# Macaron block with routed experts: expert numbers loaded into registers two slots at a time in place of sixteen

## The chip, the cores and the metric

One core of one Trainium2 chip. The metric is the device time of one execution in microseconds (us); of the kernel before there are three runs and one profiled execution.

## The reference, cut to what matters

The block adds half of a feed-forward layer, a linear attention, and half of the same feed-forward layer again to 4096 rows of 128 numbers. Each feed-forward layer holds an attention and a mixture of eight experts, of which every row uses one:

```python
idx = jnp.argmax(xf @ Wg.T, axis=-1)
for e in range(E):                       # E = 8, D = 128, DF = 512
    m = (idx == e)[:, None].astype(xf.dtype)
    h = jax.nn.relu(xf @ W1[e] + b1[e])
    out = out + m * (h @ W2[e] + b2[e])
z = _layer_norm(y + out, g2, be2)
...
x = x + 0.5 * _L0_ffn_ref(_layernorm(x), ...)
x = x + _L0_attn_ref(_layernorm(x), ...)
x = x + 0.5 * _L0_ffn_ref(_layernorm(x), ...)
```

## The kernel before, in words

The program is one block with six phases in order: load, attention, experts, linear attention, attention, experts. The change touches the two experts phases only; both run the same code (`experts_phase`).

The attention phase sorts the rows by expert into DRAM and computes 39 slots of 128 rows. A slot belongs to one expert, and which one is known only at run time: `w["expert"]` holds the 39 numbers, written by VectorE at L592. `w["base"]` holds the first row of each slot and is read by SyncE's queue, 13 values at a time (L852); the change leaves that alone.

For each slot t, the experts phase does this:

- SyncE loads the slot's rows (L862).
- TensorE transposes them (`turn`, L920), and ScalarE copies the result (`turned`, L890). ScalarE also copies the slot's first weights out of the eight experts' (`weights`, L885).
- TensorE makes the product up (`up`, L928: four matmuls, eight passes in the trace).
- VectorE adds the first bias (`bias`, L955), and ScalarE applies relu (`relu`, L896).
- TensorE makes the product down (`down`, L937 and L939: one pass and eight).
- VectorE adds the second bias (`add`, L964) and normalises: `statistics` L971, `aggregate` L978, `centre` L983, `finish` L991. The logarithm and the scale between them are ScalarE's (L901, L906).
- GpSimd scatters the rows back (L869).

Each engine's order is written out by hand. Step i of an engine runs each of its stages for slot i minus the stage's lag:

```python
# ScalarE
unrolled(act, [(logarithm, 8), (relu, 5), (scale, 8), (weights, 2), (turned, 2)], SLOTS, experts)
# TensorE
unrolled(pe, [(turn, 1), (up, 2), (down, 4)], SLOTS, experts)
# VectorE
unrolled(dve, [(centre, 5), (statistics, 4), (finish, 5), (aggregate, 4), (bias, 1), (add, 3)], SLOTS, experts)
```

Three engines need expert numbers as register values, for addresses: ScalarE for `weights` (lag 2), TensorE for `down` (lag 4), VectorE for `bias` and `add` (lags 1 and 3). `Experts.load`, called by `unrolled` ahead of a step's stages, issues one register load (TENSOR_LOAD, L122) on that engine's own instruction stream. Before the change it is called at steps 0, 16 and 32. By the lags and the limits in the code these loads hold 14, 16 and 9 values on ScalarE, 12, 16 and 11 on TensorE, and 15, 18 and 10 on VectorE, which reads again those that its larger lag still needs. The multiplication of the number for an address is a register instruction at each use (FUSED_REGOPS in the trace) in both versions.

Ahead of its first slot TensorE runs 20 matmuls that only keep it busy (L99).

Of the kernel before, what the change touches and what calls it, by code (L numbers as in the profile page):

```python
# [23 lines left out]
SLOTS = NT + E - 1  # L24
REGION = N + P
TAILS = 2 * E - 1
LOADED_AT_ONCE = 16
SPARE = TAILS * P
ROW = 2 * D + 4
EPS_LN, EPS_LA = 1e-5, 1e-6  # L30
# [34 lines left out]
def unrolled(engine, stages, count, experts):  # L65
# [4 lines left out]
    for i in range(count + depth):  # L70
        if i % LOADED_AT_ONCE == 0:
            experts.load(i, LOADED_AT_ONCE)
        for stage, lag in stages:
# [38 lines left out]
class Experts:  # L112


    def __init__(self, nc, w, engine, lags):
        self.nc, self.w, self.engine, self.lags = nc, w, engine, lags

    def load(self, i, n):
        lo, hi = max(i - max(self.lags), 0), min(i + n - min(self.lags), SLOTS)
        if lo >= hi:  # L120
            return
        _, values = self.nc.values_load_multi_w_load_instructions(  # L122
            self.w["expert"][0:1, lo:hi], engines=[self.engine], min_val=0, max_val=E - 1,
            skip_runtime_bounds_check_because="an expert is a sum of E - 1 values that are 0 or 1")
        self.of_slot = dict(zip(range(lo, hi), values))

    def of(self, t):
        return self.of_slot[t]
# [1360 lines left out]
```

## Time and profile before

| what | us |
|---|---|
| median of 3 runs (lowest, highest) | 568.19 (567.53, 569.22) |
| the profiled execution: its own time | 567.83 |
| the profiled execution: span of the trace | 566.0 |
| busy in the span: TensorE matmul, VectorE, ScalarE, GpSimd | 474.5, 441.7, 360.6, 300.8 |
| first experts phase, from the start of product down of slot 0 to that of slot 35 | 121.9 to 201.1 |
| second experts phase, the same | 472.3 to 552.8 |

In the trace an engine's name with a q behind it (ACTq, DVEq, PEldq) is the stream of instructions that its sequencer handles itself: register loads, register arithmetic, waits. They don't count as busy. PE is the matmul, PEld the weight load that goes ahead of it. A row of the timeline has start and duration in us, engine, line, operation, names, shape and count, and in brackets the engine's idle time before it with what ended it; "issue" means that the profile shows no semaphore behind the wait.

### The profile page before, as it was taken

What the parts mean: (1) busy time and instruction counts of PE and PEld (TensorE: products, weight loads), DVE (VectorE), ACT (ScalarE), POOL (GpSimd) and SP (SyncE); (2) the same over time, 40 slices, a digit from 0 to 9 for tenths busy, and PEclk for the clock granted to TensorE, in tenths of its full rate; (3) what the DMA queues carried; (4) which work ended last, traced back from release to release, by engine and by line L of the source; (5) the groups of instructions that cost most, each with busy time, mean ns of one, the idle gap of its engine ahead of it and who ended that gap; (6) DMA issues with size and microseconds to landing.
All of it is one profiled execution on the core that took longest, in us unless ns stands there. A gap on an engine that the chain in (4) does not pass through costs nothing.

```text
span 566.0 us, 14012 instructions
## 1 busy us (share of the span) xinstructions
PE 474.5 (84%) x3576; PEld 376.3 (66%) x3576; DVE 441.7 (78%) x1467; ACT 360.6 (64%) x1139; POOL 300.8 (53%) x306
## 2 busy tenths in 40 slices
PE   5599986499799955899999999889998658979994
PEld 4477664399699853465655666547766448979994
DVE  6989996338487874699999999889998435758786
ACT  5367756258587854777667776547775508668883
POOL 1413765704244453899888899423366551424444
PEclk9899999599989996999999999989999669989998
DMA  9800112553233015000000000000012155313301
GB/s 284 352 5 11 59 55 79 163 163 98 61 85 98 30 43 148 2 2 1 1 2 2 2 1 1 2 1 2 30 50 76 68 165 153 101 57 87 90 30 39
DMA packets 27037, 38.17 MB, mean 67 GB/s; under 512 B 4192, under 2 KB 22624, under 8 KB 26432
## 3 DMA queue, kind: packets, MB, share of 16 engines
q1 hardware_dynamic: 20560, 21.58, 12.8%
q0 software_dynamic: 5568, 13.64, 6.9%
q10 hardware_dynamic: 832, 2.05, 1.4%
q8 instruction: 32, 0.52, 0.4%
q14 instruction: 45, 0.37, 0.2%
HBM read 23.63 MB, written 16.69 MB: 71 GB/s over the span
## 4 chain that ended last, share of the span: by engine, by line
PE 45%; DVE 23%; issue 14%; ACT 9%; DMA 3%; POOL 2%; ACTq 2%; DVEq 2%; POOLq 0%; SPq 0%
PE e_h L928 9%; PE e_o L939 9%; DVE a_prod L427 5%; PE la_bank_qkv L1315 3%; PE la_bank_sumB L1306 2%; PE la_bank_sumA L1306 2%; PE la_bank_sumC L1306 2%; DVE la_prod L1104 2%; DVE e_hb L955 2%; DVE a_stats L492 2%; ACT a_n L614 2%; PE la_bank_cross L1342 2%; DVE a_ranked L520 2%; ACTq L122 2%; DVE a_weighted L475 1%
## 5 line engine op out<-in xcount | busy, mean ns | idle before, releaser
L405 POOL DMA_INDIRECT rows_sorted<-w_rows,a_where x64 | 61.9, 967 | 54.6 <-DVE a_where L555 39.6
L928 PE MATMUL e_h<-e_yT,e_w 128*128 128x128 f32 x624 | 85.3, 281 | 4.9 <-DVE e_hb L955 4.9
L939 PE MATMUL e_o<-w_w,e_hT 128*128 x624 | 84.9, 281 | 0.0
L928 PEld LDWEIGHTS e_h<-e_yT,e_w 128*128 128x128 f32 x624 | 77.9, 196 | 5.8 <-issue 5.8
L939 PEld LDWEIGHTS e_o<-w_w,e_hT 128*128 128x128 f32 x624 | 78.3, 197 | 0.0
L1189 POOL TENSOR_TENSOR la_kv<-la_relu,w_values 128x1152 f32<-128x1152 f32 x32 | 69.5, 2173 | 7.7 <-ACT la_relu L1258 7.7
L869 POOL DMA_INDIRECT out<-e_out,e_rows x39 | 37.4, 958 | 62.9 <-DVE e_out L991 59.6
L955 DVE TENSOR_TENSOR e_hb<-e_h,w_late 128x512 f32<-128x512 f32 x78 | 53.9, 691 | 21.6 <-PE e_h L928 21.4
L869 POOL DMA_INDIRECT rows_x<-e_out,e_rows x39 | 37.2, 954 | 62.0 <-DVE e_out L991 61.1
L885 ACT ACTIVATE e_w<-w_w 128x512 f32 x78 | 48.1, 616 | 13.9 <-issue 12.5
L896 ACT ACTIVATE e_hT<-e_hb 128x512 f32<-128x512 f32 x78 | 48.6, 623 | 5.3 <-DVE e_hb L955 3.0
L890 ACT ACTIVATE e_yT<-e_turn,w_early 128x128 f32<-128x128 f32 x78 | 35.3, 452 | 22.1 <-PE e_turn L920 20.5
L991 DVE SCALAR_TENSOR_TENSOR e_out<-e_zg,e_rstd,e_rows 128x128 f32<-128x128 f32 x78 | 27.3, 350 | 25.7 <-ACT e_rstd L906 21.3
L389 POOL TENSOR_TENSOR w_rows<-a_n,w_wide 128x512 f32<-128x512 f32 x16 | 20.4, 1276 | 50.4 <-ACT a_n L614 50.2
L427 DVE SCALAR_TENSOR_TENSOR a_prod<-a_bank,w_early,a_qT 128x512 f32<-128x512 f32 x64 | 43.5, 741 | 2.6 <-PE a_bank L718 2.4
L1115 DVE TENSOR_REDUCE la_sums<-la_prod 128x144 f32<-128x1152 f32 x32 | 43.3, 1353 | 0.3
L475 DVE TENSOR_TENSOR a_weighted<-a_bank,a_att 128x512 f32<-128x512 f32 x64 | 42.1, 681 | 1.6 <-PE a_bank L726 1.5
L775 PE MATMUL a_bank<-w_const,a_weighted 128*128 128x128 f32 x256 | 36.0, 281 | 4.6 <-DVE a_weighted L475 4.6
L775 PEld LDWEIGHTS a_bank<-w_const,a_weighted 128*128 128x128 f32 x256 | 29.6, 143 | 13.9 <-DVE a_weighted L475 6.8
L1171 POOL TENSOR_TENSOR la_rs<-la_qk,w_const 128x128 f32<-128x128 f32 x64 | 32.6, 531 | 9.3 <-ACT la_qk L1232 9.2
L901 ACT ACTIVATE e_log<-e_moments,w_eps 128x1 f32<-128x1 f32 x78 | 22.3, 285 | 22.9 <-DVE e_moments L978 13.0
L983 DVE SCALAR_TENSOR_TENSOR e_zg<-e_a,e_moments,w_g2h 128x128 f32<-128x128 f32 x78 | 26.8, 343 | 11.4 <-issue 11.4
(155 smaller groups left out, 1214.9 us busy)
## 6 DMA issues: line engine op xcount, KB each, us to landing
e_rows<-rows_sorted SPq DMA_DIRECT2D x78, 130.0 KB, 2.2
w_w<-in_w SPq DMA_DIRECT2D x2, 2048.0 KB, 12.8
w_rows<-in_x SPq DMA_DIRECT2D x8, 256.0 KB, 5.4
w_rows<-rows_x SPq DMA_DIRECT2D x7, 256.0 KB, 4.5
rows_sorted<-in_tails ACTq DMA_DIRECT2D x8, 130.0 KB, 3.8
rows_sorted<-in_tails SPq DMA_DIRECT2D x8, 130.0 KB, 4.2
rows_sorted<-w_rows,a_where POOLq DMA_INDIRECT x64
rows_sorted<-in_tails SPq DMA_DIRECT2D x1, 910.0 KB, 5.6
```

Of the source, the lines that this page charges most:

```text
L405: pool.indirect_dma_start(dram["sorted"], bass.IndirectOffsetOnAxis(ap=where[:, j * S + s:j * S + s + 1], axis=0), rows[:, s, j, :], None) ...
L427: dve.scalar_tensor_tensor(prod[u][:, s * SB:(s + 1) * SB].rearrange("p (t b) -> p t b", t=S), pk[:, :].rearrange("p (t b) -> p t b", t=S) ...
L475: dve.tensor_tensor(weighted[:, s * SB:(s + 1) * SB].rearrange("p (g d) -> p g d", d=HD1), pv[:, :].rearrange("p (g d) -> p g d", d=HD1), ...
L775: last = pe.matmul(pO[:, s * P:(s + 1) * P], weighted[:, s * SB + t * P:s * SB + (t + 1) * P], ident, is_transpose=True, start=(t == 0), s ...
L869: pool.indirect_dma_start(dst, bass.IndirectOffsetOnAxis(ap=row[:, 2 * D:2 * D + 1].bitcast(I32), axis=0), out[u][:, :], None).then_inc(se ...
L885: act.activation(w1[u % 2][:, :], w["w1"][:, bass.ds(e * DF, DF)], ACT.Copy).then_inc(sem["w1"], 1)
L896: act.activation(hT[u % 2][:, :], hb[u % 2][:, :], ACT.Relu).then_inc(sem["hT"], 1)
L928: last = pe.matmul(pH[u % 2][:, k * P:(k + 1) * P], w1[u % 2][:, k * P:(k + 1) * P], yT[u % 4][:, :], start=True, stop=True)
L939: last = pe.matmul(pO[u % 2][:, 0:D], hT[u % 2][:, k * P:(k + 1) * P], w["w2"][:, bass.ds(e * DF + k * D, D)], start=False, stop=(k == NC ...
L955: dve.tensor_tensor(hb[u % 2][:, :].rearrange("p (k b) -> p k b", k=NC), pH[u % 2][:, :].rearrange("p (k b) -> p k b", k=NC), bcast_last(w ...
L1115: dve.tensor_reduce(sums[t % 2][:, :], prod[t % 2][:, :].rearrange("p (g d) -> p g d", d=HD2), AX.X, ALU.add)\
L1189: pool.tensor_tensor(kv[t % 4][:, :].rearrange("p (h m d) -> p h m d", m=HM, d=HD2), k.unsqueeze(2).to_broadcast(size), bcast_last(values[ ...
```

## The change

`LOADED_AT_ONCE` goes from 16 to 2, so `unrolled` calls `Experts.load` at every even step. A load now begins at the first slot not yet loaded, and the values of slots that a stage still needs are kept in a dictionary from the loads before. ScalarE, TensorE and VectorE issue 20 loads each in a phase, in place of 3. All hold two values, but for one of a single value on each engine. VectorE no longer reads any number twice.

```diff
-LOADED_AT_ONCE = 16
+LOADED_AT_ONCE = 2
...
         self.nc, self.w, self.engine, self.lags = nc, w, engine, lags
+        self.of_slot, self.loaded = {}, 0
 
     def load(self, i, n):
-        lo, hi = max(i - max(self.lags), 0), min(i + n - min(self.lags), SLOTS)
+
+        lo, hi = self.loaded, min(i + n - min(self.lags), SLOTS)
         if lo >= hi:
             return
         _, values = self.nc.values_load_multi_w_load_instructions(
             self.w["expert"][0:1, lo:hi], engines=[self.engine], min_val=0, max_val=E - 1,
             skip_runtime_bounds_check_because="an expert is a sum of E - 1 values that are 0 or 1")
-        self.of_slot = dict(zip(range(lo, hi), values))
+        self.of_slot = {t: self.of_slot[t] for t in range(max(i - max(self.lags), 0), lo)}
+        self.of_slot.update(zip(range(lo, hi), values))
+        self.loaded = hi
```

## Rows read from the trace of the kernel before

**Rows 1.** Timeline of the first experts phase: slot 0's product down, then one step.

```profile
121.94 0.27 PE L937 MATMUL e_o<-w_const,e_yT 128*128 128x128 f32 x1
...
139.66 0.28 ACT L901 ACTIVATE e_log<-e_moments,w_eps 128x1 f32<-128x1 f32 x1
139.84 0.62 ACT L896 ACTIVATE e_hT<-e_hb 128x512 f32<-128x512 f32 x1
139.99 0.27 PE L937 MATMUL e_o<-w_const,e_yT 128*128 128x128 f32 x1
140.36 0.19 ACT L906 ACTIVATE e_rstd<-e_log 128x1 f32<-128x1 f32 x1
140.45 0.62 ACT L885 ACTIVATE e_w<-w_w 128x512 f32 x1
140.59 0.35 DVE L991 SCALAR_TENSOR_TENSOR e_out<-e_zg,e_rstd,e_rows 128x128 f32<-128x128 f32 x1 [0.26 <-ACT e_rstd L906]
140.88 0.14 PEld L920 LDWEIGHTS e_turn<-w_const,e_rows 128*128 128x128 f32 x1
140.98 0.69 DVE L955 TENSOR_TENSOR e_hb<-e_h,w_late 128x512 f32<-128x512 f32 x1
141.30 0.46 ACT L890 ACTIVATE e_yT<-e_turn,w_early 128x128 f32<-128x128 f32 x1 [0.23 <-PE e_turn L920]
141.79 0.34 DVE L983 SCALAR_TENSOR_TENSOR e_zg<-e_a,e_moments,w_g2h 128x128 f32<-128x128 f32 x1
```

**Rows 2.** Timeline around the register loads of step 16, first phase.

```profile
144.98 0.30 ACT L901 ACTIVATE e_log<-e_moments,w_eps 128x1 f32<-128x1 f32 x1 [3.22 <-issue]
...
150.07 0.69 DVE L955 TENSOR_TENSOR e_hb<-e_h,w_late 128x512 f32<-128x512 f32 x1
...
154.61 0.35 DVE L983 SCALAR_TENSOR_TENSOR e_zg<-e_a,e_moments,w_g2h 128x128 f32<-128x128 f32 x1 [3.65 <-issue]
...
156.36 0.35 PE L928 MATMUL e_h<-e_yT,e_w 128*128 128x128 f32 x1 [2.20 <-DVE e_hb L955]
```

**Rows 3.** Stretch: length, busy and count of PE, PEld, DVE, ACT, POOL, granted clock, DMA.

```profile
144.00:160.00 16.00, 11.43 (x85) 10.90 (x84) 9.85 (x33) 10.60 (x29) 5.25 (x6) 0.90 0.22 63
```

**Rows 4.** Product down (L937), slots 0 to 35, each phase: ns min/median/max, first and last start.

```profile
L937 PE MATMUL e_o<-w_const,e_yT x36: 272/272/421, 121.9 to 201.1; 128*128 128x128 f32 x36
...
L937 PE MATMUL e_o<-w_const,e_yT x36: 272/273/421, 472.3 to 552.8; 128*128 128x128 f32 x36
```

**Rows 5.** Register loads: ns min/median/max, first and last start; steps 16, 32, then others.

```profile
L122 ACTq TENSOR_LOAD <-w_expert x1: 3572/3572/3572, 141.3 to 141.3; - x1
L122 PEldq TENSOR_LOAD <-w_expert x1: 1122/1122/1122, 146.5 to 146.5; - x1
L122 DVEq TENSOR_LOAD <-w_expert x1: 4181/4181/4181, 150.3 to 150.3; - x1
...
L122 ACTq TENSOR_LOAD <-w_expert x1: 2082/2082/2082, 180.3 to 180.3; - x1
L122 PEldq TENSOR_LOAD <-w_expert x1: 1331/1331/1331, 183.9 to 183.9; - x1
L122 DVEq TENSOR_LOAD <-w_expert x1: 2410/2410/2410, 187.8 to 187.8; - x1
...
L367 ACTq TENSOR_LOAD <-w_tail x1: 517/517/517, 106.3 to 106.3; - x1
...
L852 SPq TENSOR_LOAD <-w_base x2: 1361/2021/2681, 109.7 to 121.8; - x2
```

**Rows 6.** Product down's register instructions between 140.0 and 141.3.

```profile
L939 PEldq FUSED_REGOPS  x4: 46/46/46, 140.5 to 140.9; - x4
```

**Rows 7.** VectorE's last operation of a slot (L991), eight slots before the first phase's end.

```profile
L991 DVE SCALAR_TENSOR_TENSOR e_out<-e_zg,e_rstd,e_rows x8: 332/352/353, 190.8 to 204.0; 128x128 f32<-128x128 f32 x8
```

**Rows 8.** Chain that ended last, at the first phase's start: start, us, what.

```profile
110.15 7.45 PE e_o L99 x40
```

## The prediction, made before the changed kernel ran

> **What bounds the kernel now.** I began with the page. Its chain that ended last gives register loads of ScalarE some 2% of the span, a large share for an instruction that computes nothing. So I listed the register loads, then went to the timeline of the first experts phase for what happens at each of them.
>
> A step in the middle of the phase comes first. Product down starts at 121.94 for slot 0 and at 139.99 for slot 9 [rows 1], which is 18.05 / 9 = 2.005 us a slot. TensorE is the bound there: every pass follows the one before. The others idle a little each step: VectorE 0.26 before its finish, waiting for ScalarE's scale, and ScalarE 0.23 before its copy of the transpose, waiting for TensorE [rows 1].
>
> At step 16 this breaks. ScalarE starts nothing for 3.22 after its copy, and VectorE nothing for 3.65; TensorE then waits 2.20 for a bias [rows 2]. "Issue" as the releaser says that no semaphore was awaited: the stream itself was held by its register load. After the long waits TensorE's granted clock falls too: its mean is 0.90 over 144 to 160 [rows 3], so a part of that stretch runs at the 1.2 GHz level and not at 2.4.
>
> What all this costs is read at the bound. From slot 0 to slot 35 product down takes 201.1 - 121.9 = 79.2 in the first phase and 552.8 - 472.3 = 80.5 in the second [rows 4]. Thirty-five undisturbed steps are 35 x 2.005 = 70.2. So the disturbances cost 9.0 and 10.3, together 19.3 us, the lost clock included. I took slot 35 as the end, because the last three slots drain in another rhythm.
>
> The load at step 0 costs nothing now. TensorE is in its 40 busy passes from 110.15 to 117.60 on the chain [rows 8], longer than any load of any engine, so removing most of that load gains nothing.
>
> **The price of a load of two.** The trace has none, so I bound it.
>
> - ScalarE: 16 values took 3.572 and 9 took 2.082 [rows 5]. That is 0.213 a value and 0.165 fixed, so 0.59 for two.
> - VectorE: 18 values took 4.181 and 10 took 2.410 [rows 5]: 0.221 a value, 0.196 fixed, 0.64 for two.
> - From below: 3.572 / 16 = 0.22 a value with nothing fixed gives 0.45.
> - From above: four values took 0.517 on ScalarE with little else running. The same 13 values took SyncE 1.361 in the quiet and 2.681 in the phase [rows 5], a factor of 1.97. Two values at no less than those four, times 1.97, are 1.02.
> - TensorE doesn't fit a line: 16 values in 1.122, 11 in 1.331 [rows 5]. I take up to 1.33 for any load there.
>
> I use 0.59 and 0.64: they come from loads of the same engine in the same phase.
>
> A page of the Trainium skill bears on this and gives two answers. Runtime: NRT & Kernel Launch, section Instruction fetch mechanics, says that a register load costs about 200 ns a register; the rows' 0.213 and 0.221 agree, and by it alone two values would cost 0.4 and the sum below would stand. Its section The launch sequence calls 1.3 us one round trip to HBM for a few words; if that held for each load here, the change would gain almost nothing (rival 3). These numbers come from SBUF, and the four values in 0.517 speak against it.
>
> **What of it is hidden.** Each load of two is issued ahead of an even step. Two steps last 4.01.
>
> *TensorE.* The register instructions of product down for the next slot are done by 140.9, and the next thing that the stream must have ready is the transpose whose weights load at 140.88 + 2.005 = 142.9 [rows 6, 1]. The passes between are queued already. That leaves some 1.7 after the fourth instruction and the issue of what follows, more than 1.33. A load costs nothing there. The long load at step 16 showed, because TensorE had just been starved and had no queue.
>
> *ScalarE.* Its load of 3.57 from 141.3 let the logarithm start at 144.98, 0.11 after its end [rows 5, 2]; without a load the logarithm comes 0.36 after the copy (139.66 + 2.005 - 141.30) [rows 1]. So a load of 0.59 delays it by 0.59 + 0.11 - 0.36 = 0.34. ScalarE's own work in a step is 2.005 - 0.23 = 1.77. Two steps with one load are 3.54 + 0.34 = 3.88, under 4.01. The limit is a load of 0.72.
>
> *VectorE.* A second loop matters: bias, relu, scale, finish, bias. Late in the phase VectorE runs behind, and its finish comes every (204.0 - 190.8) / 7 = 1.89 [rows 7]; the pieces agree, 0.69 for the bias, 0.52 from relu to scale, 0.23 to the finish, 0.39 to the next bias [rows 1], with short gaps. A step with VectorE's load has another length. It starts 0.25 after the bias, takes X, and the centre follows 0.13 after it (154.61 - 150.3 - 4.18) [rows 2, 5]. From centre to finish are 0.81 less the idle 0.26, and 0.39 to the next bias [rows 1]: 1.32 + X, for X = 0.64 so 1.96. With the other step 3.85, under 4.01. The limit is X = 0.80.
>
> The two don't add up. ScalarE's scale of slot t is its step t + 8, VectorE's finish of it step t + 5, so a late scale meets VectorE in a step without a load. The 0.34 makes relu, scale, finish and the next bias 0.34 late, but relu has 0.17 of room in the step after (139.84 against a bias that ended 140.98 - 2.005 + 0.69 = 139.67) [rows 1], and the next load counts again from TensorE's transpose. Relu ends at 140.46, and TensorE wants it at 142.0 [rows 1]: 1.5 of cover over a lateness of 0.4. If that cover were gone, each pair would cost the 0.34.
>
> **The sum.** Removed: 19.3. Added: in the ramp of each phase the pipeline has less cover, and I charge one delay of 0.3, so 0.6 in all. In the drain VectorE is late in both versions, by its backlog now and by some 0.3 then; I count nothing. Fewer values on VectorE (39 for 43) and the register instructions at each use change nothing at the bound. 19.3 - 0.6 = 18.7. Against the profiled execution's own 567.83 that is 549.1; the median of the runs stands 0.36 above that execution, so 549.5.
>
> **The rivals.**
>
> 1. *As above*, all loads hidden: 547.8 to 551.
> 2. *A load of two costs more than the line says*, because a part waits for the engine's running work to end, or because the phase is busier. For it: ScalarE's load at step 16 starts with the copy and covers all of it. Against it: both engines' two sizes lie on lines with little fixed. At 1.02 ScalarE's pair is 3.54 + 1.02 + 0.11 - 0.36 = 4.31, 0.30 over. Some 17 pairs in each of two phases give 34 x 0.30 = 10.2, and 559.7. At 0.85 it is 0.13 a pair, 4.4, and 553.9. The likelier part of this rival is 551 to 556.
> 3. *A fixed 1.3 for every load*: VectorE's pair is 1.32 + 1.3 + 1.89 = 4.51, 0.50 over, and ScalarE's 4.59, 0.58 over. 34 x 0.58 = 19.7 takes the gain away: 569, about no change. The page's round trip, named above, would be this. The 0.517 for four values excludes it in the quiet; nothing does in the phase but the lines.
> 4. *Slower*: the fixed part is most of a load, as TensorE's row allows, where 11 values took longer than 16. ScalarE then becomes the bound of the phase, with one load in each pair. It decides from 0.72 + 18.7 / 34 = 1.27. With ScalarE's shorter load as wholly fixed, 2.08, a pair is 1.36 over: 46, and 596.
> 5. *The gain isn't the loads'*: the steps lost at 16 and 32 come back, because another stall sits behind them, as a late row or a clock that falls all the same. Against it: 121.94 to 139.99 runs at 2.005 with none of it [rows 1]. Then within 0.3%.
>
> **How the numbers follow.** Chances: 0.72 for the first, 0.19 for the second, 0.02 for the third, 0.04 for the fourth, 0.03 for the fifth. The time is that of the first. The range goes from 547.5, a little under it for a ramp that costs nothing and the runs' scatter, to 556.5, which takes in the likelier part of the second. A measurement tells about 0.3%, 1.7 us, from no change. The first two cases are faster by more than that; the third and fifth are within it, but half of the third lies above: faster 0.91, same 0.04, slower 0.05.
>
> **What would show it.** In the changed profile product down of slots 0 to 35 should take 70 to 71 in each phase; steps should be 2.0 throughout, with granted clock 1.00. Register loads of two: 0.45 to 0.75 on ScalarE and VectorE. ScalarE's idle by "issue" before the logarithm should be some 0.24 (0.59 + 0.11 - 0.46 of the copy) every other step, and TensorE should have none before the transpose. The prediction is wrong if a pair of steps lasts more than 4.05: then ScalarE's load is above 0.72, or the loop through VectorE has less room than I gave it.

## The result, and the profile after

The changed kernel takes 546.92 us, the median of four runs (544.92 to 548.88); the kernel before took 567.86 in its runs beside them (566.19 to 569.22). The ratio is 0.9632, with a 95% interval from 0.9585 to 0.968. The forecast was 549.5 with a range from 547.5 to 556.5: right in direction, mechanism and nearly all of its size, and 2.6 us too high, so that the time lies 0.6 below the range. Two executions of kernels further down ran in a slower state (578.74 and 930.07 us) and are left out of every median and ratio.

Product down (now L941), slots 0 to 35, in both phases, answers to [rows 4] (ns min/median/max, first and last start), and the register loads (now L124) to [rows 5]; their x40 are the 20 of each phase. From here on, lines of the code and of the rows are those of the kernel that ran, so L941 answers to L937 of before:

```profile
L941 PE MATMUL e_o<-w_const,e_yT x36: 272/273/273, 121.9 to 192.1; 128*128 128x128 f32 x36
...
L941 PE MATMUL e_o<-w_const,e_yT x36: 272/273/273, 460.1 to 530.3; 128*128 128x128 f32 x36
...
L124 ACTq TENSOR_LOAD <-w_expert x40: 289/492/782, 110.1 to 527.6; - x40
L124 DVEq TENSOR_LOAD <-w_expert x40: 311/523/727, 110.1 to 529.6; - x40
L124 PEldq TENSOR_LOAD <-w_expert x40: 308/537/731, 119.4 to 533.3; - x40
```

The first phase took 79.2 and takes 70.2, the second took 80.4 (80.44 before rounding) and takes 70.2: thirty-five steps of 2.005 and nothing else. The longest pass of product down is 273 ns, where it was 421. Three register loads of up to 4.2 us on each engine have become twenty of about half a microsecond, and none of them holds up TensorE, the bound.

The pair of steps with the load of step 16 shows how. The timeline of that stretch answers to [rows 1] and [rows 2]; ScalarE's load lies between its copy (L894) and its logarithm (L905):

```profile
140.67 0.35 DVE L995 SCALAR_TENSOR_TENSOR e_out<-e_zg,e_rstd,e_rows 128x128 f32<-128x128 f32 x1
...
141.06 0.69 DVE L959 TENSOR_TENSOR e_hb<-e_h,w_late 128x512 f32<-128x512 f32 x1
141.26 0.46 ACT L894 ACTIVATE e_yT<-e_turn,w_early 128x128 f32<-128x128 f32 x1
141.86 0.30 ACT L905 ACTIVATE e_log<-e_moments,w_eps 128x1 f32<-128x1 f32 x1
141.95 0.27 PE L941 MATMUL e_o<-w_const,e_yT 128*128 128x128 f32 x1
...
142.80 0.35 DVE L995 SCALAR_TENSOR_TENSOR e_out<-e_zg,e_rstd,e_rows 128x128 f32<-128x128 f32 x1 [0.38 <-ACT e_rstd L910]
...
143.27 0.46 ACT L894 ACTIVATE e_yT<-e_turn,w_early 128x128 f32<-128x128 f32 x1
143.62 0.28 ACT L905 ACTIVATE e_log<-e_moments,w_eps 128x1 f32<-128x1 f32 x1
143.96 0.27 PE L941 MATMUL e_o<-w_const,e_yT 128*128 128x128 f32 x1
```

In the step with the load the logarithm starts 0.60 after the copy, in the next 0.35 after it. Product down starts every 2.01 all the same: VectorE's finish (L995) takes the lateness up, with 0.38 of waiting for the scale. The same stretch as [rows 3] (length, busy and count of PE, PEld, DVE, ACT, POOL, granted clock, DMA share, GB/s) has TensorE busy for all 16.0, where it was 11.4, VectorE for 14.4 in place of 9.9 and ScalarE for 14.9 in place of 10.6. The granted clock is at its upper level, 2.4 GHz, throughout, where the mean was 0.90:

```profile
144.00:160.00 16.00, 16.00 (x147) 16.00 (x145) 14.41 (x49) 14.94 (x41) 7.61 (x9) 1.00 0.34 94
```

Where the rest of the gain is. The spans of the two profiled executions differ by 566.0 - 543.1 = 22.9. The two stretches of slots 0 to 35 give 9.0 + 10.3 = 19.3 of it. 0.8 comes from the two drains: from slot 35's product down to the last finish it was 8.2 and 8.0, it is 7.8 and 7.6. And 2.8 lies where the change touches nothing, between the last finish of the first phase and the first product down of the second. That stretch before, then after:

```profile
209.30:472.30 263.00, 223.54 (x1403) 150.78 (x1404) 215.04 (x660) 162.37 (x598) 176.44 (x178) 0.93 0.11 35
```

```profile
199.90:460.10 260.20, 221.18 (x1403) 149.95 (x1404) 215.12 (x660) 162.88 (x598) 176.31 (x178) 0.94 0.11 36
```

The counts are the same, and so is the work of VectorE and ScalarE; the granted clock is not. Either the clock falls at other moments in every execution, or the change has moved them. The first experiment asks that.

### The profile page after: what moved, and what is told of

It reads as the page before. It is cut to its first block, busy times and chain, and to the rows that moved or that the text cites. A ratio compares the mean times of both kernels' runs of the same rounds, so it can differ in the third digit from the quotient of the medians.

```text
span 543.1 us, 14114 instructions
## 1 busy us (share of the span) xinstructions
PE 464.3 (85%) x3576; PEld 369.8 (68%) x3576; DVE 444.5 (82%) x1467; ACT 365.1 (67%) x1139; POOL 300.9 (55%) x306
## 4 chain that ended last, share of the span: by engine, by line
PE 34%; DVE 12%; issue 7%; ACT 5%; POOL 1%; DVEq 0%; DMA 0%; ACTq 0%; POOLq 0%
PE e_h L932 6%; PE e_o L943 6%; DVE a_prod L431 2%; PE la_bank_sumB L1310 2%; PE la_bank_sumA L1310 2%; PE la_bank_qkv L1319 2%; PE la_bank_sumC L1310 2%; DVE la_prod L1108 2%; PE la_bank_cross L1346 2%; PE e_o L99 1%; ACT a_n L618 1%; PE la_bank_out L1357 1%; PE a_bank L779 1%; DVE a_stats L496 1%; PE la_bank_out L1358 1%
## 5 line engine op out<-in xcount | busy, mean ns | idle before, releaser
L932 PE MATMUL e_h<-e_yT,e_w 128*128 128x128 f32 x624 | 82.6, 275 | 0.0
L943 PE MATMUL e_o<-w_w,e_hT 128*128 x624 | 82.3, 275 | 0.0
L932 PEld LDWEIGHTS e_h<-e_yT,e_w 128*128 128x128 f32 x624 | 75.8, 192 | 0.0
L943 PEld LDWEIGHTS e_o<-w_w,e_hT 128*128 128x128 f32 x624 | 75.8, 192 | 0.0
L959 DVE TENSOR_TENSOR e_hb<-e_h,w_late 128x512 f32<-128x512 f32 x78 | 54.0, 692 | 22.0 <-PE e_h L932 21.3
L894 ACT ACTIVATE e_yT<-e_turn,w_early 128x128 f32<-128x128 f32 x78 | 35.5, 455 | 16.3 <-PE e_turn L924 13.6
L995 DVE SCALAR_TENSOR_TENSOR e_out<-e_zg,e_rstd,e_rows 128x128 f32<-128x128 f32 x78 | 27.4, 351 | 13.8 <-ACT e_rstd L910 11.4
L665 ACT ACTIVATE w_rows<-w_rows,a_nmr,a_rstd 128x128 f32<-128x128 f32 x64 | 26.3, 482 | 11.8 <-DVE a_nmr L507 11.5
L1319 PE MATMUL la_bank_qkv<-w_late,la_nT 128*128 128x384 f32 x64 | 28.6, 529 | 5.3 <-ACT w_values L1252 4.5
```

Source lines behind the costliest of these rows:

```text
L932: last = pe.matmul(pH[u % 2][:, k * P:(k + 1) * P], w1[u % 2][:, k * P:(k + 1) * P], yT[u % 4][:, :], start=True, stop=True)
L943: last = pe.matmul(pO[u % 2][:, 0:D], hT[u % 2][:, k * P:(k + 1) * P], w["w2"][:, bass.ds(e * DF + k * D, D)], start=False, stop=(k == NC ...
L959: dve.tensor_tensor(hb[u % 2][:, :].rearrange("p (k b) -> p k b", k=NC), pH[u % 2][:, :].rearrange("p (k b) -> p k b", k=NC), bcast_last(w ...
```

## The experiments

Twelve kernels ran. A time with a ratio is a median, and the ratio is to executions of the kernel before that were timed in turn with it on the same chip; the five with a single time aren't compared by it but by the length of their stretches. "Phase" is from now on the time from slot 0's to slot 35's product down, 70.17 us where nothing disturbs it.

**The changed kernel once more**, with no edit.

> The changed kernel once more, nothing altered. Product down of slots 0 to 35 takes 70.2 us in both phases again. In question is the stretch between the experts phases, from the last finish (L995) of the first to the first product down (L941) of the second: 263.0 us in the profile of before, 260.2 in that of the changed kernel, where the granted clock stayed at 1.00 some 20 us longer. Theory A, the clock's falls come at moments that differ from execution to execution: the runs fall in groups some 3 us apart, those with the mean clock 0.946 and those with 0.938, and this profile can show 260 or 263. Theory B, the experts phase ends earlier and this alone sets where the clock falls: every execution of this kernel shows 260.2, and the runs scatter for another reason.

Median 547.31 (545.64 to 548.6), ratio 0.9658 (0.9598 to 0.9717). Both phases are 70.17 again, but the stretch between them is 264.5. Within it the granted clock of this execution fell to 1.2 GHz at 366.5, for 6.8 us. In the kernel before it had fallen at 368.5, for 3.4 us, and the first execution of the same kernel kept 2.4 GHz there. The stretch between the phases, and 20 us of it, in this run:

```profile
199.30:463.80 264.50, 223.94 (x1403) 151.36 (x1404) 214.61 (x660) 162.58 (x598) 176.36 (x178) 0.93 0.11 35
...
360.00:380.00 20.00, 16.40 (x160) 11.79 (x159) 15.77 (x45) 8.76 (x24) 5.01 (x4) 0.83 0.00 1
```

and the same time in the first execution of the changed kernel:

```profile
360.00:380.00 20.00, 16.48 (x177) 12.05 (x177) 18.66 (x54) 11.59 (x33) 5.02 (x4) 1.00 0.01 2
```

So the 2.8 can't be put down to the change: the same kernel now has 264.5, more than the 263.0 of before. The clock is the cause of the difference between its two executions. Set beside each other from the end of the first phase on, their VectorE operations run in step, and this execution drops 2.6 us behind just where its clock falls. The four runs of the first measurement fall in two groups in the same way: 544.92 and 545.86 at a mean clock of 0.946 over the whole run, 547.98 and 548.88 at 0.938.

**Four and eight at a time.**

```diff
-LOADED_AT_ONCE = 2
+LOADED_AT_ONCE = 4      # and 8
```

> Loads of four values, every fourth step. Loads of two took 0.49 us on ScalarE in the changed kernel and one value 0.29, so four take some 0.9. Theory of cover: ScalarE is late by 0.9 + 0.11 - 0.36 = 0.65 once in four steps that leave it 4 x 0.235 = 0.94, and relu has 1.5 before TensorE waits: product down of slots 0 to 35 stays at 70.2, time within 1 us of the changed kernel, 546 to 548. Rival, what counts is whether a single load passes the 0.72 of the prediction: 9 loads a phase cost some 0.2 each, 3 to 4 us more, 550.

> Loads of eight values, every eighth step: some 1.7 us each on ScalarE, 1.9 on VectorE. Theory of cover: ScalarE is late by 1.7 + 0.11 - 0.36 = 1.45, just under the 1.5 that TensorE has before it wants relu's output, and eight steps give back 8 x 0.235 = 1.9. So TensorE waits for little: 0 to 0.5 a load, 4 loads a phase, 547 to 551; product down of slots 0 to 35 70.2 to 72. Rival, the stall is proportional to the values loaded: half of the gain is lost, 557.

Four: 549.17 (547.08 to 551.25), ratio 0.9692 (0.9626 to 0.9757), both phases 70.17. The theory of cover holds there and the rival falls. But the drains, from slot 35's product down to the last finish, are longer than in the changed kernel, 8.8 and 8.5 for 7.8 and 7.6. These 1.9 us are as much as the 1.9 between the medians of this kernel and of the one above. Its loads, by engine:

```profile
L941 PE MATMUL e_o<-w_const,e_yT x36: 272/273/273, 121.6 to 191.8; 128*128 128x128 f32 x36
...
L124 ACTq TENSOR_LOAD <-w_expert x22: 280/912/987, 109.6 to 532.8; - x22
L124 DVEq TENSOR_LOAD <-w_expert x20: 959/964/1428, 109.7 to 531.4; - x20
L124 PEldq TENSOR_LOAD <-w_expert x20: 328/333/776, 119.1 to 535.3; - x20
```

Eight: 565.36 (561.76 to 566.4), ratio 0.9978 (0.9944 to 1.0012); its phases are 76.28 and 75.91.

```profile
L941 PE MATMUL e_o<-w_const,e_yT x36: 272/273/327, 121.2 to 197.4; 128*128 128x128 f32 x36
...
L124 ACTq TENSOR_LOAD <-w_expert x12: 279/1758/1893, 109.8 to 548.0; - x12
L124 PEldq TENSOR_LOAD <-w_expert x12: 331/590/779, 114.6 to 550.4; - x12
L124 DVEq TENSOR_LOAD <-w_expert x10: 1241/1979/2060, 109.9 to 537.6; - x10
```

I had charged eight at most 2 a phase; it costs 6, for four loads some 1.5 each. That is 11.8 in the two phases, nearer to the rival's half of the gain than to my theory, and the drains are 1.2 longer. The time is 18 above that of the changed kernel, so nearly the whole gain is gone from it, but a third of the loss lies outside the two phases. The stretch between the phases, which the change doesn't touch, takes 269.0 in this execution, where executions of the changed kernel have 260.2 to 264.9:

```profile
205.70:474.70 269.00, 225.59 (x1403) 153.05 (x1404) 216.86 (x660) 162.78 (x598) 176.79 (x178) 0.92 0.11 35
```

Its operations drop behind those of the changed kernel at falls of the clock there too. Whether the longer phases move those falls wasn't tried.

One estimate of why eight steps don't pay a long load back is that VectorE's loop gives back only 2.005 - 1.89 = 0.12 a step. How ScalarE's 1.76 and VectorE's 1.98 share the 1.5 wasn't taken apart.

The rows hold something odd as well. Four values take 0.91 on ScalarE and 0.96 on VectorE, and 0.33 on TensorE; eight take 1.76 and 1.98, and 0.59. TensorE's lag is 4, so its loads begin at slots 8, 12, 16. ScalarE's begin at 6, 10, 14 (lag 2), VectorE's at 7, 11, 15 (lag 1). The 16 values of the kernel before began at slot 12 on TensorE and took 1.12, and at slot 14 on ScalarE and took 3.57 [rows 5]. The new theory: it matters whether a load begins at a multiple of four values.

**All numbers ahead of the phase**, three loads of 13 at step 0, of which those from slots 13 and 26 begin at no multiple of four.

```diff
-LOADED_AT_ONCE = 2
+LOADED_AT_ONCE = 64
...
+        values = []
+        for at in range(lo, hi, 13):
+            values += self.nc.values_load_multi_w_load_instructions(
+                self.w["expert"][0:1, at:at + 13], ...)[1]
```

> All 39 numbers are loaded at step 0, in three loads of 13 on each engine, 0.145 to 0.16 us a value with little else running: 5.7 us on ScalarE, 6.3 on VectorE, both under TensorE's 7.4 us of busy passes. Steps hold no load. Theory of cover: the loads of two were already hidden, so nothing more is won: 546 to 548, 70.2 us for slots 0 to 35. Rival, the loads of two still cost something in ramp and drain: up to 1 us faster in the two phases.

Median 561.43 (560.58 to 563.58), ratio 0.9921 (0.9889 to 0.9952), far from the 547 expected. The phases are free of stalls (70.17 both), but they begin late:

```profile
L943 PE MATMUL e_o<-w_const,e_yT x36: 272/273/273, 128.3 to 198.5; 128*128 128x128 f32 x36
...
L126 ACTq TENSOR_LOAD <-w_expert x3: 1436/2821/3207, 110.7 to 115.4; - x3
L126 DVEq TENSOR_LOAD <-w_expert x3: 1515/2943/3220, 110.8 to 115.6; - x3
L126 PEldq TENSOR_LOAD <-w_expert x3: 1303/3103/3108, 114.7 to 119.2; - x3
```

TensorE's loads stand behind its busy passes in the stream. They begin only at 114.7 and last to 119.2 + 3.1 = 122.3, while the passes themselves end near 117 [rows 8]: the passes cover one long load, not three. The 13 values from slot 0 took 1.3 to 1.5, 13 from slot 13 or 26 took 2.8 to 3.2, though no step of the phase had begun yet.

**The theory of fours, at the kernel before's own size.** The bound of each load is rounded up to a multiple of four; with 16 at a time this is the kernel before but for where its loads begin. The second kernel does it with 4 at a time.

```diff
-LOADED_AT_ONCE = 2
+LOADED_AT_ONCE = 16      # and 4
...
-        lo, hi = self.loaded, min(i + n - min(self.lags), SLOTS)
+        lo, hi = self.loaded, min((i + n - min(self.lags) + 3) // 4 * 4, SLOTS)
```

> Sixteen at a time as in the kernel before, but every load begins at a multiple of four slots and ends at one (ScalarE and VectorE load 16, 16 and 7 values, TensorE 12, 16 and 11). The loads seen so far fall in two sorts: those that begin at a multiple of four take 0.07 to 0.15 us a value on the values that fill a four (TensorE: 4 in 0.33, 8 in 0.59, 16 in 1.12), the others 0.2 to 0.27 (TensorE: 2 in 0.54, 13 in 3.1). Theory of fours: ScalarE's load at step 16 falls from 3.57 to 1.1 to 1.5, VectorE's likewise, the stalls shrink to what the room hides, product down of slots 0 to 35 takes 70.2 to 73, and the time is 547 to 553 with nothing else changed. Rival, the price is set by how busy the chip is in the phase: ScalarE's load stays at 3.5, 79 to 80 a phase, 566.

> Four at a time, every load a whole four. Theory of fours: 0.3 to 0.5 us a load in place of 0.91 to 0.96, at or below the load of two; product down of slots 0 to 35 stays at 70.2, and the last slot's follows slot 35's by 4.3 as in the changed kernel, not by 5.2 or 5.0 as with loads of four from a number between. Time that of the changed kernel within 1 us: 546 to 548. Rival (busy chip): 0.9 a load, 549.

Sixteen: 551.1 (550.61 to 552.02), ratio 0.9762 (0.9706 to 0.9818). The first phase and its loads at step 16:

```profile
L941 PE MATMUL e_o<-w_const,e_yT x36: 272/272/273, 122.5 to 193.3; 128*128 128x128 f32 x36
...
L124 ACTq TENSOR_LOAD <-w_expert x1: 1019/1019/1019, 141.8 to 141.8; - x1
L124 PEldq TENSOR_LOAD <-w_expert x1: 1124/1124/1124, 144.5 to 144.5; - x1
L124 DVEq TENSOR_LOAD <-w_expert x1: 1106/1106/1106, 148.3 to 148.3; - x1
```

ScalarE's 16 values took 3.572 from slot 14 [rows 5] and take 1.019 from slot 16; TensorE's began at a multiple of four in both and stay at 1.12. The phases fall from 79.2 and 80.4 to 70.9 and 70.6, 18.1 of the 19.3 that the two phases had to give. So most of the stall of the kernel before came from where its loads began, not from how many values they held. The spans of the two profiled executions differ by nearly as much, 566.0 - 548.7 = 17.3. The medians differ by less, 564.38 - 551.1 = 13.3; the executions of the kernel before that lie behind that median reach from 562.71 to 568.72.

Four: 548.83 (546.36 to 549.71), ratio 0.9722 (0.9665 to 0.9778), both phases 70.17; the four values are now 0.31, 0.34 and 0.33 long:

```profile
L124 ACTq TENSOR_LOAD <-w_expert x20: 305/307/709, 110.7 to 520.9; - x20
L124 DVEq TENSOR_LOAD <-w_expert x20: 340/344/1057, 110.8 to 527.2; - x20
L124 PEldq TENSOR_LOAD <-w_expert x20: 327/332/774, 120.2 to 530.9; - x20
```

That is shorter than two values in the changed kernel, but those are hidden already. One expectation missed: the last slot's product down follows slot 35's by 4.8 and 4.4, not by 4.3, though by less than the 5.2 and 4.9 of the other loads of four. The last load on each engine holds three values and takes 0.71 to 0.77, the upper ends of the rows but for VectorE's first load of all.

**A second load for ScalarE or VectorE, its values unused.**

```diff
+        if self.engine in [mybir.EngineType.Activation]:      # and DVE
+            self.nc.values_load_multi_w_load_instructions(self.w["expert"][0:1, lo:hi], ...)
```

> The changed kernel, but ScalarE issues each of its loads of two a second time and doesn't use the values; the output is unchanged. 2 x 0.49 = 0.98 on ScalarE at every other step. By the prediction's sum for ScalarE (3.54 + 0.98 + 0.11 - 0.36 = 4.27 a pair) its limit of 0.72 is passed: 0.26 a pair, product down of slots 0 to 35 takes 74 to 75. Rival, lateness of ScalarE is taken up by the 1.5 that relu has before TensorE waits, as far as a pair can give it back: 70.2.

> The changed kernel, but VectorE issues each of its loads of two a second time and doesn't use the values; the output is unchanged. 2 x 0.525 = 1.05. By the prediction the step with the load is 1.32 + 1.05 = 2.37, the other 1.89, the pair 4.26 against 4.01: product down of slots 0 to 35 takes 74 to 75, and the limit of 0.80 holds. Rival, the loop through ScalarE hides more of it than that: 70.2 to 72.

These told nothing of the question: the unused loads aren't in the program that ran, both traces have the same 40 loads on each engine as the changed kernel. They serve as two more executions of it. One took 545.69 with 260.95 between the phases at a mean clock of 0.941 in that stretch, the other 549.3 with 264.9 at 0.929. Here too the clock is what differs.

**The cover of each engine, with loads whose values are used.** ScalarE reads its numbers twice, VectorE twice, TensorE four times.

```diff
+        sets = [self.nc.values_load_multi_w_load_instructions(...)[1]
+                for _ in range(2 if self.engine == mybir.EngineType.Activation else 1)]
+        values = list(zip(*sets)) if len(sets) > 1 else sets[0]
...
-    act.activation(w1[u % 2][:, :], w["w1"][:, bass.ds(e * DF, DF)], ACT.Copy)
+    act.activation(w1[u % 2][:, :], w["w1"][:, bass.ds((e[0] + e[1]) * (DF // 2), DF)], ACT.Copy)
```

VectorE's kernel uses `e[0]` for the first bias and `e[1]` for the second; TensorE's has four sets and uses `e[k]` in product down's pass `k`.

> The changed kernel, but ScalarE issues each of its loads of two twice, and the address is made from the sum of both copies, so that neither can be dropped; the result is the same. 2 x 0.49 = 0.98 ahead of every other step. Theory of the prediction (limit 0.72 on ScalarE): a pair lasts 3.54 + 0.98 + 0.11 - 0.36 = 4.27, so 0.26 a pair, and product down of slots 0 to 35 takes 74 to 75. Rival: ScalarE's own work without its waits is less than 1.77 a step, since it also waits for VectorE's bias, and only the loop's 0.12 a step counts; the pair stays under 4.01 or nearly: 70.2 to 72.

> The changed kernel, but VectorE issues each of its loads of two twice, one copy for the first bias and one for the second, so that neither can be dropped. 2 x 0.525 = 1.05. Theory of the prediction (limit 0.80): 1.32 + 1.05 + 1.89 = 4.26 a pair against 4.01, so 0.25 a pair, and product down of slots 0 to 35 takes 74 to 75. Rival, the loop through ScalarE hides more: 70.2 to 72.

> The changed kernel, but TensorE issues each of its loads of two four times, one copy for each of the four matmuls of product down. 4 x 0.54 = 2.15 ahead of every other step. Theory of the prediction: 1.7 are hidden behind passes already queued, so 0.4 to 0.5 a pair shows ahead of the transpose, product down of slots 0 to 35 takes 77 to 79. Rival, TensorE's stream has less ahead than that, because it must also issue the step's other instructions in the time: 1.0 or more a pair, 87 and above.

ScalarE: 548.42. Two loads in each pair of steps, and the phases are still 70.17:

```profile
L943 PE MATMUL e_o<-w_const,e_yT x36: 272/273/273, 121.9 to 192.0; 128*128 128x128 f32 x36
...
L124 ACTq TENSOR_LOAD <-w_expert x80: 279/496/990, 109.7 to 531.0; - x80
```

Only the drain is longer, by 0.5 and 0.4. The timeline of ScalarE says why my limit of 0.72 for its load was wrong:

```profile
140.10 0.28 ACT L907 ACTIVATE e_log<-e_moments,w_eps 128x1 f32<-128x1 f32 x1
...
141.12 0.61 ACT L891 ACTIVATE e_w<-w_w 128x512 f32 x1
141.64 0.44 ACT L896 ACTIVATE e_yT<-e_turn,w_early 128x128 f32<-128x128 f32 x1
142.39 0.30 ACT L907 ACTIVATE e_log<-e_moments,w_eps 128x1 f32<-128x1 f32 x1 [0.31 <-issue]
...
144.06 0.28 ACT L907 ACTIVATE e_log<-e_moments,w_eps 128x1 f32<-128x1 f32 x1
```

The loads begin at 141.2 and 141.8 here. The first doesn't wait for the copy of the transpose (L896, at 141.64) to start, as it did at step 16 of before, but begins beside the copy of the weights (L891). The copy shows no wait for TensorE before it, so the transpose was there already and ScalarE ran late. Of 1.04 of loads only 0.31 show as idle time, and this pair of steps lasts 3.96 (the logarithms two steps apart start at 140.10 and 144.06), just under TensorE's 4.01.

VectorE: 558.1, both phases 74.08.

```profile
L943 PE MATMUL e_o<-w_const,e_yT x36: 272/273/273, 122.5 to 196.5; 128*128 128x128 f32 x36
...
L124 DVEq TENSOR_LOAD <-w_expert x80: 320/522/933, 110.5 to 543.0; - x80
```

The limit of 0.80 worked out from VectorE's loop foretold 74 to 75, and the rival 70.2 to 72, so the reading of that loop stood its test.

TensorE: 584.81, phases of 86.38 and 86.50, where my cover of 1.7 foretold 77 to 79 and the rival 87 and above. It came out close to the rival. The phase and the loads, then the weight loads around one stall:

```profile
L943 PE MATMUL e_o<-w_const,e_yT x36: 272/273/273, 123.7 to 210.1; 128*128 128x128 f32 x36
...
L124 PEldq TENSOR_LOAD <-w_expert x160: 301/540/771, 119.7 to 574.0; - x160
```

```profile
130.33 0.97 PEld L945 LDWEIGHTS e_o<-w_w,e_hT 128*128 128x128 f32 x8
132.12 0.14 PEld L926 LDWEIGHTS e_turn<-w_const,e_rows 128*128 128x128 f32 x1 [0.82 <-issue]
```

Four loads last about 2.45 with the gaps between them and cost each of the 17.5 pairs (86.38 - 70.17) / 17.5 = 0.93; the stall shown has 0.82. So the cover is 2.45 - 0.93 = 1.5 and not 1.7. One load of 0.54 is far inside either.

**All numbers ahead of the phase, with loads that begin at 0, 16 and 32.**

```diff
-        for at in range(lo, hi, 13):
+        for at in range(lo, hi, 16):
```

> All numbers at step 0, in loads of 16, 16 and 7 that begin at a multiple of four. Loading 39 numbers in thirteens took TensorE 7.5 us after 114.7 and moved product down of slot 0 from 121.9 to 128.3. Theory of fours: 1.1 + 1.1 + 0.8 = 3.0 on TensorE, done at 117.7 where its busy passes end at 117.6; slot 0 at 122.0 to 122.5, no load in any step, 70.2 to slot 35, and the time that of the changed kernel within 1 us, 546 to 549. Rival, loads that follow each other are slow whatever their number: slot 0 at 127 or later, 559 to 561.

Median 551.57 (549.6 to 551.72), ratio 0.9763 (0.9672 to 0.9854), phases 70.17.

```profile
L943 PE MATMUL e_o<-w_const,e_yT x36: 272/273/273, 123.0 to 193.2; 128*128 128x128 f32 x36
...
L126 PEldq TENSOR_LOAD <-w_expert x3: 1075/1130/1296, 114.6 to 117.2; - x3
```

TensorE's three loads end at 118.3, where loads of 13 had ended at 122.3, and the phase begins at 123.0 in place of 128.3. The loads of 13 had moved it by 6.4, of which 5.3 are gone, and the rival falls. The other 1.1 and the time, 551.6 where 546 to 549 was expected, are misses that weren't followed up. No kernel of these beats the changed one: once every load is hidden, shortening it gives nothing.

## Why the prediction was right, and where it missed

**The bound and what the stalls cost.** Right. The phases run at TensorE's 2.005 a step, and the 9.0 and 10.3 came back.

**The price of two values.** 0.59 and 0.64 were forecast, 0.49 and 0.52 measured, inside the bounds of 0.45 and 1.02. The line through two sizes gave the right order because all four loads behind it begin at no multiple of four (slots 14, 30, 13 and 29), and loads of two have no fast form either; its fixed part was too large. The upper bound's reason was wrong: the factor of 1.97 between SyncE's two loads [rows 5] is not a quiet and a busy chip, it is slot 0 against slot 13. With all numbers loaded ahead of the phase, ScalarE's 13 values from slot 13 took 3.2 at once behind those from slot 0, which took 1.4. The rule of the Trainium skill (Runtime: NRT & Kernel Launch, section Instruction fetch mechanics) of about 200 ns a register agrees with loads that begin at no multiple of four and with loads of two, 0.22 to 0.27 a value here. It doesn't agree with loads of whole fours that begin at a multiple of four: these took 0.06 to 0.09 a value inside the phases, and the measurement decides.

**What hides the loads.** All three are hidden, as forecast. VectorE's limit of 0.80 stood its test. ScalarE's of 0.72 was too strict, by the early start of the load shown above; TensorE's cover is 1.5 for 1.7. Neither changed the forecast, but the 1.7 would have failed where loads are longer. ScalarE's idle time by "issue" before the logarithm is 141.86 - 141.26 - 0.46 = 0.14 for the 0.24 forecast, the shorter load being the difference.

**The sum, the step that failed.** The removed 19.3 is right to 0.1. "Added" was wrong in both of its terms. The ramp's 0.6 isn't paid: slot 0's product down starts at 121.90, and before it did at 121.94. And the drain isn't nothing, it gains 0.8: VectorE had come into it with a backlog: its last bias (L955, then L959) started 3.3 after slot 35's product down, and now starts 2.9 after. I had set that backlog equal to the 0.3 of the new kernel. Together these are 1.4 of the 2.6.

**The range.** The other 1.2 isn't traced to one cause. It is smaller than what the clock outside the experts' steps does between executions of one kernel, up to 4.7 us, and smaller than the doubt in the sum's start: 568.19 was the median of three runs, and nineteen later ones of the kernel before have 566.41 (562.52 to 569.0). The low end of 547.5 left 2 us for the ramp and the runs together, since three runs of the kernel before lay within 1.7. The ten executions of the changed kernel lie between 544.92 and 549.3, five of them inside the range and five below, so that on which side the median fell was in part luck. I had treated the clock's falls between the phases as part of the program, and a range that took them as varying would have reached to 546 or below.

**The rivals.** The dearer load (2) fell: the loads are cheaper, and no pair exceeds 4.01. The fixed 1.3 (3) and the slower case (4) fell with the same row: TensorE's 11 values took longer than 16 because three of them fill no four, not because most of a load is fixed. Rival 5 fell as the stalls went with their loads. What none of them had is that 18.1 of the 19.3 could be had with sixteen at a time.

## What to carry to other kernels

A register load stops its engine's own stream, so weigh its length against what is queued on that engine and against the slack of the loop behind it, in time per load and not on average: one load of half a microsecond every two steps cost nothing, loads of 1.8 and 2.0 every eight steps cost 6 us in each phase. Let such a load begin at a multiple of four values, and hold whole fours, before making it smaller. Look at the drain as well: loads of four that cost no step still made the two drains 1.9 longer. And before naming a gain outside the stretch that was changed, run the same kernel twice and compare the granted clock there.

## What the runs showed of the hardware that was not expected

Inside the phases, loads that begin at a multiple of four 4-byte values take 0.31 to 0.34 for 4 values, 0.59 for 8 (TensorE) and 1.02 to 1.12 for 16. Otherwise 4 take 0.91 to 0.96, 8 take 1.76 to 1.98 and 16 take 3.57. The first load of a phase can be longer: VectorE's 16 values from slot 0 took 2.0, and why wasn't tried. Two values take 0.49 to 0.54 wherever they begin: TensorE's loads in the changed kernel begin at 0, 2, 4 and so on, and those between 124 and 190 us are all alike:

```profile
L124 PEldq TENSOR_LOAD <-w_expert x16: 532/536/541, 127.1 to 187.4; - x16
```

So a fast load wants four values at a time as well as such a beginning. The lengths of mixed loads add up that way: from slot 36 three values take 0.71 to 0.77; 7 values from slot 32 take 0.97 to 1.05, one four and three more; 11 from slot 28 take 1.33, two fours and three more. And the fours count from a load's beginning: 16 values from slot 14 pass over three whole fours and are slow all the same. That holds on ScalarE, VectorE and TensorE. What it comes from wasn't tried. It isn't known whether the step is four values or 16 bytes, nor whether it is the place of the first value or the number of the first register that has to fall on it.

The granted clock falls to its lower level at other moments in executions of one and the same kernel, without any change in the work, and with it the stretch between the phases moved between 260.2 and 264.9. Whether a change inside the phases moves those falls as well stays open: loads of eight have 269.0 there in the one execution that was traced.
